# Two-layer transformer block: the second attention stage without GpSimd elementwise work

## The diff under test

GpSimd keeps the norm seeds, the gathers and the first-layer adds. TensorE starts each output product with a one-row matmul that brings the bias in. The residual is stored straight from x, before h takes its place, and ScalarE's copy of h waits for that store. The shared stage adds h to its result before the gate, since h still lies in x.

```diff
-                pool.tensor_tensor(x[:, :, c, 0:D], x[:, :, c, 0:D], w["bog"][:], ALU.add).then_inc(sp_, 1)
...
-                pool.wait_ge(fv, FV(c, "h"))
-                reach(pool, stored, 16 * c)
-                pool.tensor_tensor(xp[:], h[:], k["gbrow"][:], ALU.mult).then_inc(fp, 1)
-                apart(pool, fp, FP(c, "gate"), seen_p)
-                pool.tensor_tensor(xp[:], xp[:], x[:, :, c, 0:D], ALU.add).then_inc(fp, 1)
...
             def store(c):
-                sp.wait_ge(fp, FP(c, "x"))
-                sp.dma_start(dram["xres"].rearrange("(b c p) d -> p b c d", b=B, p=P)[:, :, c, :], xp[:]).then_inc(stored, 16)
+                sp.wait_ge(ov, OV(c, "x"))
+                reach(sp, fa, FA(c - 1, "keep"))
+                sp.dma_start(dram["xres"].rearrange("(b c p) d -> p b c d", b=B, p=P)[:, :, c, :], x[:, :, c, 0:D]).then_inc(stored, 16)
...
             def keep(c):
 
-                act.wait_ge(fp, FP(c, "x"))
+                act.wait_ge(fv, FV(c, "h"))
+                act.wait_ge(stored, 16 * (c + 1))
                 act.copy(x[:, :, c, 0:D], h[:]).then_inc(fa, 1)
...
             def add(c):
                 v.wait_ge(ot, OT(c, "out"))
-                apart(v, sp_, SP(c, "bias"), seen_v)
+                if not isinstance(c, int) or c > 2:
+                    v.wait_ge(g_p, GA(NC - 1 - 2, "x"))
                 v.tensor_tensor(x[:, :, c, 0:D], x[:, :, c, 0:D], bd(Y2), ALU.add).then_inc(ov, 1)
...
                 for b in range(B):
+                    pe.matmul(Y2[:, b * D:(b + 1) * D], w["one"][:], w["bog"][0:1, b, :], start=True, stop=False)
                     for g in range(T2):
-                        ins = pe.matmul(Y2[:, b * D:(b + 1) * D], z[:, b, g, :], w["wog"][:, b, g, :], start=g == 0, stop=g == T2 - 1)
+                        ins = pe.matmul(Y2[:, b * D:(b + 1) * D], z[:, b, g, :], w["wog"][:, b, g, :], start=False, stop=g == T2 - 1)
                 ins.then_inc(ot, 1)
...
                 v.wait_ge(sw.down_a, sw.DN(un.u, "tile3"))
+                v.tensor_tensor(o, o, tiles[:, bass.ds(4 * un.u, 4), 0:D], ALU.add).then_inc(mixed, 1)
+                v.wait_ge(mixed, MX(un.u, "added"))
                 v.tensor_tensor(o, o, k["gbrow"][:, bass.ds(un.pair, 1), :].to_broadcast([P, 4, D]), ALU.mult).then_inc(mixed, 1)
...
                     v.wait_ge(sw.down_a, sw.DN(un.u, f"tile{j}"))
+                    v.tensor_tensor(o, o, tiles[:, 4 * un.u + j, 0:D], ALU.add).then_inc(tail, 1)
+                    v.wait_ge(tail, 3 * j + 1)
                     v.tensor_tensor(o, o, k["gbrow"][:, un.pair, :], ALU.mult).then_inc(tail, 1)
```

More of the change, by code:

```diff
@@ L1191, in layer1_weights @@
     w["wog"] = sb("wog1", [P, B, T2, D], F32, s)
-    w["bog"] = sb("bog1", [P, B, D], F32, s)
+    w["bog"], w["one"] = sb("bog1", [P, B, D], F32, s), sb("one_row", [1, P], F32, s)
     w["cb"], w["sb"] = sb("cbrow", [P, B, D], F32, s), sb("sbrow", [P, B, D], F32, s)
@@ L1222, in layer1_attention @@
         z = t("b_z", [P, B, T2, P])
-        h, xp = t("c_h", [P, B, D]), t("c_x", [P, B, D])
+        h = t("c_h", [P, B, D])
         hfT = t("c_hT", [P, T2, TOK])
         lg, top, topi = t("c_logits", [P, B, E1]), t("c_top", [P, B, 8]), t("c_topi", [P, B, 8], U32)
-        sv, sp_, sa, st = (sem(n, s) for n in ("scores_vec", "scores_pool", "scores_act", "scores_pe"))
+        sv, sa, st = (sem(n, s) for n in ("scores_vec", "scores_act", "scores_pe"))
         pv, pa = sem("probs_vec", s), sem("probs_act", s)
@@ L1245, in layer1_attention @@
         WA, WT_ = Steps("hi sb cb"), Steps("ga gb sb cb")
-        seen_v, seen_p = (sem(f"win_seen_{e}", s) for e in ("vec", "pool"))
+        seen_v, one_row = sem("win_seen_vec", s), sem("one_row_set", s)
         NV, NP, NA, NT_ = Steps(LN_VEC), Steps(LN_POOL), Steps("h"), Steps("xT")
-        SV, SP = Steps("win0 win1 qk"), Steps("bias")
+        SV = Steps("win0 win1 qk")
         SA, ST = Steps("win0 win1 pairs vT"), Steps("qk scores vT")
@@ L1252, in layer1_attention @@
         FV = Steps(LN_VEC + "scale h logits top topi kept".split())
-        FP = Steps(LN_POOL + ["gate", "x"])
+        FP = Steps(LN_POOL)
         FA, FT_ = Steps("hT keep"), Steps("hT logits")
@@ L1323, in ffn_add @@
                 pool.wait_ge(g_p, GA(c - 2, "x"))
+            pool.memset(w["one"][:], 1.0).then_inc(one_row, 1)
             gather(0)
@@ L1334, in _ @@
             gather(4)
-            def bias(c):
-                if isinstance(c, int) and c < 2:
-                    pool.wait_ge(g_v, GA(c, "x"))
-                pool.tensor_tensor(x[:, :, c, 0:D], x[:, :, c, 0:D], w["bog"][:], ALU.add).then_inc(sp_, 1)
             def route(c):
                 norm_pool(pool, lnf, fp, k["mhalf"], fv, FV(c, "eps"))
-                pool.wait_ge(fv, FV(c, "h"))
-                reach(pool, stored, 16 * c)
-                pool.tensor_tensor(xp[:], h[:], k["gbrow"][:], ALU.mult).then_inc(fp, 1)
-                apart(pool, fp, FP(c, "gate"), seen_p)
-                pool.tensor_tensor(xp[:], xp[:], x[:, :, c, 0:D], ALU.add).then_inc(fp, 1)
             def turn(c, a, b, d, more):
@@ L1351, in turn @@
                     norm(c + 2)
-                    if c == 0:
-                        pool.wait_ge(wv, WV(0, "bog"))
                     pool.wait_ge(nv, NV(c + 2, "xn"))
-                if a:
-                    bias(c)
                 if isinstance(c, int) and c <= 2:
@@ L1692, in out @@
                 reach(pe, ov, OV(c - 1, "x"))
+                if isinstance(c, int) and c == 0:
+                    pe.wait_ge(one_row, 1)
+                    pe.wait_ge(wv, WV(0, "bog"))
                 for b in range(B):
+                    pe.matmul(Y2[:, b * D:(b + 1) * D], w["one"][:], w["bog"][0:1, b, :], start=True, stop=False)
                     for g in range(T2):
-                        ins = pe.matmul(Y2[:, b * D:(b + 1) * D], z[:, b, g, :], w["wog"][:, b, g, :], start=g == 0, stop=g == T2 - 1)
+                        ins = pe.matmul(Y2[:, b * D:(b + 1) * D], z[:, b, g, :], w["wog"][:, b, g, :], start=False, stop=g == T2 - 1)
                 ins.then_inc(ot, 1)
@@ L1946, in shared_and_routing @@
         stream_in, mixed = [sem(f"sw_stream_in{q}", s) for q in range(2)], sem("sw_mixed", s)
-        MX, tail = Steps("gated whole"), sem("sw_mixed_last", s)
+        MX, tail = Steps("added gated whole"), sem("sw_mixed_last", s)
         wts_a, wts_v, rt_v, rt_a, rt_t, rt_p = (sem(n, s) for n in ("sw_split_act", "sw_split_vec", "slots_vec", "slots_act", "slots_pe", "slots_pool"))
@@ L1994, in store_last @@
             def store_last(un):
-                sp.wait_ge(tail, 2 * 4)
+                sp.wait_ge(tail, 3 * 4)
                 send(un)
@@ L2182, in mix_tiles @@
                     v.wait_ge(sw.down_a, sw.DN(un.u, f"tile{j}"))
+                    v.tensor_tensor(o, o, tiles[:, 4 * un.u + j, 0:D], ALU.add).then_inc(tail, 1)
+                    v.wait_ge(tail, 3 * j + 1)
                     v.tensor_tensor(o, o, k["gbrow"][:, un.pair, :], ALU.mult).then_inc(tail, 1)
-                    v.wait_ge(tail, 2 * j + 1)
+                    v.wait_ge(tail, 3 * j + 2)
                     v.tensor_tensor(o, o, stream[:, un.q, j], ALU.add).then_inc(tail, 1)
```

## The computation

```python
# second layer; x is (4, 1024, 256), float32
h = _layernorm(x) * (1 + ca) + sa
x = x + ga * _L1_attn_ref(h, ...)          # windows of 64, step 32; 16 heads; out @ W_out + b_out
h = _layernorm(x) * (1 + cb) + sb
x = x + gb * _L1_ffn_ref(h, ...)           # h + shared_mlp(h) + two routed experts of 16
```

## Baseline

| what | value |
|---|---|
| median of 3 runs | 1385.8 us (1384.28 to 1387.55) |
| the profiled execution's own span | 1381.6 us |
| PE, DVE, ACT, POOL busy over the span | 87%, 60%, 40%, 39% |
| 800 to 840 us: PE, DVE, ACT, POOL busy | 32.52, 34.88, 16.70, 17.44 us of 40 |
| GpSimd's h*gb, one a chunk (L1345) | 8 times, started 744.7 to 930.5 us |
| TensorE's granted clock, 800 to 840 us | 0.91 |

### Profiler output for the unedited kernel

One profiled execution on the slowest core, in us unless ns is written; L12 is line 12 of the kernel. 1 busy time (PEld: TensorE's weight loads), 2 busy tenths in 40 slices (PEclk: granted clock), 3 DMA queues, 4 the chain that ended last, 5 costly groups with the idle time before them and its releaser, 6 DMA issues. The chain is left out here.

```text
span 1381.6 us, 21045 instructions
## 1 busy us (share of the span) xinstructions
PE 1197.1 (87%) x7224; PEld 1057.1 (77%) x7224; DVE 828.1 (60%) x1718; ACT 550.6 (40%) x1011; POOL 541.4 (39%) x396
## 2 busy tenths in 40 slices
PE   4889999999999999982777888755999799999995
PEld 3668888888888888871666776644887699999994
DVE  1455776655445555545677888865555566666662
ACT  3335566544221111212253434423443355555552
POOL 2222334222200000006664224220567378888886
PEclk9869999999999999995888899966999899999998
DMA  7001110101109971113111000005444667767662
GB/s 260 31 19 40 35 46 17 46 16 28 35 20 136 166 121 39 40 28 132 32 31 47 16 15 15 31 16 169 157 165 155 169 149 161 162 163 169 148 122 39
DMA packets 107260, 116.99 MB, mean 85 GB/s; under 512 B 12574, under 2 KB 98046, under 8 KB 107058
## 3 DMA queue, kind: packets, MB, share of 16 engines
q1 hardware_dynamic: 63954, 70.94, 17.0%
q0 software_dynamic: 21552, 33.91, 11.2%
q10 hardware_dynamic: 21680, 11.16, 6.2%
HBM read 69.29 MB, written 46.55 MB: 84 GB/s over the span
## 5 line engine op out<-in xcount | busy, mean ns | idle before, releaser
L2274 POOL DMA_INDIRECT out<-expert_out,ew_idx x80 | 139.7, 1746 | 34.4 <-issue 20.4
L1315 POOL DMA_INDIRECT gathered<-ffn_out,slots x32 | 35.9, 1122 | 237.7 <-POOLq L251 226.3
L243 PE MATMUL X<-expert_hin,ew_h 128*128 128x320 f32 (+1 forms) x384 | 120.7, 314 | 2.4 <-DVE expert_hin L1877 1.7
L244 PE MATMUL X<-expert_hin,ew_h 128*128 128x320 f32 (+1 forms) x384 | 119.8, 312 | 0.0
L245 PE MATMUL X<-expert_hin,ew_l 128*128 128x320 f32 (+1 forms) x384 | 119.7, 312 | 0.0
L2283 POOL DMA_INDIRECT ew_gains<-batch_gates,ew_batch x80 | 90.4, 1131 | 43.9 <-issue 22.9
L650 ACT ACTIVATE f_parts<-X 128x512 fp32r<-128x512 f32 x66 | 35.8, 595 | 179.3 <-PE X L1153 179.3
L799 DVE TENSOR_TENSOR f_parts<-f_hid,f_parts 128x512 fp32r<-128x512 f32 x64 | 58.0, 907 | 81.6 <-ACT f_parts L571 81.5
L1145 PE MATMUL Y<-rw,f_hS 128*128 (+1 forms) x396 | 100.5, 402 | 0.0
L1163 PE MATMUL X<-rw,f_parts 128*128 (+1 forms) x264 | 93.9, 394 | 1.5 <-DVE f_parts L908 1.5
L2025 POOL DMA_INDIRECT expert_rows<-x,slot x64 | 66.5, 1038 | 58.2 <-DVE x L2135 38.5
(11 more groups left out here) (394 smaller groups left out, 3527.5 us busy)
## 6 DMA issues: line engine op xcount, KB each, us to landing
expert_rows<-a_mem ACTq DMA_DIRECT2D x1, 10320.0 KB, 91.1
ew_rows<-expert_rows SPq DMA_DIRECT2D x16, 645.0 KB, 4.5
ew_raw<-in_L_ffn_w_gate SPq DMA_DIRECT2D x16, 352.0 KB
ew_raw<-in_L_ffn_w_up SPq DMA_DIRECT2D x16, 352.0 KB
a_xn<-ffn_rows SPq DMA_DIRECT2D x33, 128.0 KB, 2.2
ffn_out<-f_hid SPq DMA_DIRECT2D x33, 128.0 KB, 1.7
staging<-in_L_ffn_w SPq DMA_DIRECT2D x8, 512.0 KB, 3.6
x_residual<-c_x SPq DMA_DIRECT2D x8, 512.0 KB, 2.9
```

Source lines behind the costliest of these rows:

```text
L243: pe.matmul(out, wh, xh, start=start, stop=False)
L244: pe.matmul(out, wh, xl, start=False, stop=False)
L2274: pool.indirect_dma_start(dram["out"], bass.IndirectOffsetOnAxis(idx[:, un.q, j:j + 1], 0), sw.out[:, un.q, j, :], None, compute_op=ALU.ad ...
```

## Timing with the edit

The kernel now needs 0.55% more time.

The changed kernel took 1392.8 us (1389.83 to 1398.09) against 1385.8 us; the ratio is 1.0055, with a 95% interval of 1.0039 to 1.0071. It is slower by about 7 us. The profiled execution of the kernel after took 1389.83 us, with a span of 1388.1 us against 1381.6 us.

The account below looks back on a forecast made before the run. VectorE's instruction order was taken to set the attention's turn, about 26.5 us. Steady turns 18, first turns 4, last turns and stage end 4, less 2 for the shared stage, made 24 us faster: 1362 us, between 1350 and 1375.

Parts of the forecast that it names:

- GpSimd stretches VectorE's score instructions, and without it they are short: Attention scores: beside GpSimd adds or multiplies, medians 2219 and 1322 ns; at best 321 and 484 ns.
- 26 us for the whole attention: Attention gains: 18 us in five steady turns, 4 in the first three, 4 in the last two and stage end.
- The add that makes z falls from 2.0 to 1.2 us: Attention, VectorE's 128x1024 add: 2.03 us beside a GpSimd operation, another add of that size 1.21 us alone.
- the sum of some 4 us a turn: Steady attention turn: about 1.9 + 0.8 + 0.8 to 2.0 us removed from VectorE's order.
- Four more matmuls cost 1.9 us, of which 0.5 us shows in a turn: Attention output product: four bias matmuls add about 1.9 us to TensorE, perhaps 0.5 us a turn not hidden.
- TensorE has 3.1 us of slack in a turn, so the bias hides: Attention turn: TensorE's projections idle 3.1 us for VectorE's window rest, so most of the bias matmuls' time is hidden.
- The tail of the attention gains: Last two turns and stage end: no longer waiting for GpSimd's sum and its store, they give about 4 us.
- The shared stage pays 2 us for the add of h, as TensorE works underneath: Shared stage: 1.23 us VectorE add in seven units, four short ones; under TensorE's gate and up products, charged 2 us.
- The strongest way to the other side: Layout, not GpSimd, slows VectorE: nothing saved, 8 x 1.9 us bias and 10 us adds, about 1405 us; slower 0.05.

## Looking back

### Why the prediction was wrong

The prediction was 1362 us, between 1350 and 1375 us, faster with a chance of 0.92. Measured were 1392.8 us against 1385.8 us, slower by 0.55% (0.39% to 0.71%).

**The main cause is the one-row bias matmul on TensorE.** With the bias matmuls left out, and everything else as changed, the kernel took 1365.4 us beside 1386.9 us for the kernel before, 1.5% faster. With the same matmuls in, but over 128 rows instead of one, it took 1376.5 us, 0.7% faster. So of the 2.06% (about 28 us) between the change and the kernel without a bias matmul, the one row makes 1.25% (about 17 us), more than the whole loss of 7 us, and the matmuls as such 0.8% (about 11 us). The prediction had charged the bias matmuls 0.5 us a turn.

**GpSimd stretches VectorE's score instructions, and without it they are short: right.** Their medians fell from 2219 to 339 ns and from 1322 to 486 ns. With the bias matmuls left out, seven turns of the attention took 185.8 - 164.6 = 21.2 us less than before; the prediction had 26 us for the whole attention. The Trainium skill, page "SBUF — State Buffer", section "Who interferes with whom", says that a VectorE instruction with two inputs in SBUF contends with a GpSimd instruction that reads SBUF. The trace agrees: the second score instruction, which has two such inputs, took 2.11 to 2.46 us beside GpSimd's adds and 0.48 us alone.

**The add that makes z falls from 2.0 to 1.2 us: wrong.** It takes 2.00 to 2.05 us in every turn of the kernel after, with GpSimd silent. Its length was its own: in the kernel before it had taken 2.02 us with no GpSimd instruction beside it, and the comparison with another add of the same size misled. Only the 3.3 to 3.8 us that it took in two turns before were GpSimd's doing. It also runs ahead of the scores, not between them and the next window. That the sum of some 4 us a turn came out near (28.1 us before, 24.0 us without bias matmuls) was luck: in the steady turns the two score instructions together mostly took 4.5 us and not the 3.5 us of their medians, and that made up for the term that was not there.

**Four more matmuls cost 1.9 us, of which 0.5 us shows in a turn: this is the step that failed.** The price was taken from eight 128-row matmuls, and for 128 rows it holds: 5.18 - 3.45 = 1.7 us. The matmuls of the change have one row. The output product grew from 3.45 to 6.65 us, 3.2 us, as the weight loads idled 0.33 us at each of the eight changes between one and 128 rows. With the changes cut from eight to two, and the same number of bias columns, it took 5.46 us, with 128 rows throughout 5.18 us. The Trainium skill, page "TensorEngine Tiling (Array Packing)", section "Key Properties", says that a change of tiling mode drains TensorE. A drain would look like the 0.33 us in the loads and the 0.2 us net for a change; whether a one-row matmul among 128-row ones is such a change of mode, no run here shows. The Trainium skill, page "TensorE: Matmul & The Clock Gate", section "LDWEIGHTS (loading the stationary operand)", says that a load's time goes by its columns and not by its rows; the traces agree, 198 ns is the mean of the bias loads with one row and again with 128.

**TensorE has 3.1 us of slack in a turn, so the bias hides: wrong.** The slack was VectorE's lateness, and the change itself took that away. Once VectorE was some 4 us faster, TensorE's product came last: VectorE waited for it in seven turns, 27.9 us in all, 12.8 us of them in the last. The turn went only from 28.1 to 27.0 us; without bias matmuls it was 24.0 us, with 128-row bias matmuls 25.4 us. So the matmuls showed even at 1.7 us a product, with 1.4 us a turn. A gap on one engine and the saving on the engine that caused it were both booked, though they are the same time.

**The tail of the attention gains: wrong, and the largest single item.** From the last but one product to the last h the kernel before took 37.3 us, the kernel after 46.3 us. That ate the 5.2 us that the turns had gained. Of the 9 us, 7.5 us are the last product and 1.6 us the logits right behind it. The last product began at the 1.2 GHz level in both kernels, after stretches in which TensorE had been busy 9 us of 14 or 15. Before, the clock rose to 2.4 GHz within the product, which took 5.0 us; after, it stayed low for the whole 12.5 us. With 128 rows it rose again, in a product of 7.1 us; with one row and only two changes it stayed low for nearly all of 10.2 us. Without bias matmuls it rose too, in products of 5.0 and 6.3 us in two traces. That one-row matmuls go with a clock that stays low is shown by these traces, and by a further one of the change without the shared stage's add, whose attention is the same (12.5 us again). Why it is so is open.

**The shared stage pays 2 us for the add of h, as TensorE works underneath: wrong in the mechanism, and near in the size by luck.** The trace shows the add in series: from the first down product to the last the shift grew by 9.1 us, against seven adds of 1.23 us. The units are 14.9 us apart with the add, 13.6 us in the kernel before and in both kernels that leave the add out. In six units TensorE waited for VectorE's product of gate and up, 3.0 us together, and another 2.5 us for the input behind it. Less reached the end: over the whole stage the shift grew from 3.8 to 6.5 us, by 2.7 us. Between the first rows and the first down product 3.5 us came back; the granted clock was 1.00 from 960 to 980 us there, where the kernel before had 0.83. And the kernel before waited for the experts' rows anyway: 4.25 us passed between its last store and the experts' first matmul, 0.83 us after. Leaving the add out of the changed kernel brought 1389.2 us, about 0.4% less than the change; leaving it out where the bias was out as well brought nothing measurable. It is the lesser cause, and its exact price in the whole time was not settled.

**The strongest way to the other side** was that the layout alone makes VectorE's instructions slow. It did not happen for the scores; the time went to that side by another road, which had no place among the rivals. The prediction gave 1405 us for it, where its terms (1385.8, 8 x 1.9 and 10 us) add up to 1411 us.

### What to carry to other kernels

When work is moved to an engine that has a gap, ask who causes the gap: if the change speeds up the engine that causes it, the gap is gone, and the moved work is on the path. A matmul that only adds a row of bias was not priced by its size here: as a 128-row matmul like its neighbours (weights 1/128, the bias in all partitions) it made the kernel 1.25% faster. Even so the bias matmuls cost 0.8% against a kernel with none; another place for the bias was not tried. And an extra pass in an engine's fixed order is best charged in full within its stage, until the trace shows a wait of that engine which it can fill: here seven adds of 1.23 us moved the last down product by 9.1 us.

### What was not expected of the hardware

- A one-row weight load between 128-row ones leaves the loads idle for 0.33 us at each change, 0.2 us net of the product's length, though the load itself takes 198 ns in the mean, as with 128 rows.
- TensorE's clock stayed at 1.2 GHz through 12.5 us of products with one-row matmuls among them, though the engine was busy for 13.00 of 13 us, and through nearly all of 10.2 us with the one-row matmuls in front. With 128-row matmuls of the same number and columns it rose in the course of a product of 7.1 us.
- The 128x1024 add that makes z took 2.0 us alone, the other adds of that size 1.21 to 1.23 us. Why is open.
